# Neighbour counts in four column strips, and a branch ahead of the build

### What is the reference?

```python
h = relu(layernorm(x));  x = x + segment_sum(h[src], dst) @ W.T + b
h = tanh(relu(layernorm(x)) @ W_in + b_in)
deg = clip(segment_sum(ones, dst), 1.0)[:, None]
for _ in range(12):
    agg = segment_sum(h[src], dst) / deg
    diff = tanh(gelu(agg @ W1 + b1) @ W2 + b2)
    h = h + (diff - decay * h) * dt
x = x + h
```

### What does the change do?

Seven matmuls of 128 stationary columns, one behind each block, become seven of 32 columns in four strips of TensorE's columns, issued together at block 2 of the next tile. Block j goes to strip j mod 4, so its counts lie in row 32 (j mod 4) + j // 4 of the bank. The maximum and the reciprocal work on all 128 rows, and two transfers write the counts to memory where one did. TensorE's branch for overflowing edges stands ahead of the build, runs the build's handshakes without its products, and the separate counting and summing inside it are gone.

```diff
-        def degrees(k, j):
+        def degrees(k):
             rows = HALF if k == KT - 1 else P
-            return nc.tensor.matmul(DEG, sum_in_row[j][0:rows, :], adj_block(k, j)[0:rows, :], start=False,
-                                    stop=True, skip_group_check=True)
+            for j in range(J):
+                column = DEG_COLUMNS * (j % DEG_TILES)
+                last = nc.tensor.matmul(DEG[column:column + DEG_COLUMNS, :],
+                                        sum_in_row[j // DEG_TILES][0:rows, 0:DEG_COLUMNS], adj_block(k, j)[0:rows, :],
+                                        start=False, stop=True, skip_group_check=True, tile_position=(0, column))
+            return last
...
                 read_flag(pe, "pe")
+                with overflowed(pe, "pe"):
+
+                    for k in range(KT):
+                        pe.wait_ge(s_soh, k + 1)
+                        pe.wait_ge(s_doh, (k + 1) * len(LAYERS))
+                        for j in range(J):
+                            wait(pe, s_bankfree, k * J + j + 1 - len(BUILD))
+                            nc.tensor.matmul(build_bank(k, j)[:, 0:WJ], eye, zeros[:, 0:WJ], start=True, stop=True)\
+                                .then_inc(s_mused, 1)
...
                         if k >= 1:
-                            degrees(k - 1, j)
+                            if j == 2:
+                                pe.wait_ge(s_bankfree, k * J)
+                                degrees(k - 1)
...
-            @block.tensor
-            def _(pe):
-                with overflowed(pe, "pe"):
-                    pe.sem_inc(s_ohused, 2)
...
-                    nc.tensor.matmul(DEG, one_column_g[:, 0:P], adj[:, 0:WJ], start=False, stop=True)
-                    for c in range(AHEAD):
-                        for k in range(KT - 1):
-                            sum_ahead(k, c)
...
-            rdeg_rows = rdeg[0:J, 0:WJ]
+            rdeg_rows = rdeg[:, 0:WJ]
...
-                        sp.dma_start(rdeg_dram.rearrange("(j m) -> j m", j=J), rdeg_rows).then_inc(s_rdegout, 16)
+                        for r in range(2):
+                            lo, hi = r * DEG_TILES, min((r + 1) * DEG_TILES, J)
+                            sp.dma_start(rdeg_dram[lo * WJ:hi * WJ].rearrange("(j m) -> j m", m=WJ), rdeg[r:(hi - lo - 1) * DEG_COLUMNS + r + 1:DEG_COLUMNS, 0:WJ])\
+                                .then_inc(s_rdegout, 16)
...
-                for j in range(J):
-                    last = degrees(KT - 1, j)
-                last.then_inc(s_degsum, 1)
+                degrees(KT - 1).then_inc(s_degsum, 1)
...
-                link(nc.vector.tensor_scalar(rdeg_rows, DEG[0:J, :], 1.0, None, ALU.max))
+                link(nc.vector.tensor_scalar(rdeg_rows, DEG, 1.0, None, ALU.max))
```

More of the change, by code:

```diff
@@ L342, in graph_layers_kernel @@
         DEG = ps[J][:, 0:WJ]
+        DEG_TILES, DEG_COLUMNS = 4, P // 4
         def bank_at(table, n):
@@ L374, in sum_ahead, with edge_rows, overflowed @@
                                  stop=(k == KT - 2 and h == 1))
+        EG = 400
+        assert E <= P * EG
+        onehot_dst = rdeg[:, 0:NP].bitcast(F16)
+        iota_dst = parts[:, 0:NP]
+        src_f, dst_f = state[:, 0:EG], state[:, EG:2 * EG]
+        src_g, dst_g = state[:, 2 * EG:3 * EG].bitcast(I32), state[:, 3 * EG:4 * EG].bitcast(I32)
+        onehot_src = state[:, 4 * EG:4 * EG + P].bitcast(F16)
+        iota_g = state[:, 4 * EG + P:4 * EG + P + P // 2].bitcast(F16)
+        def edge_rows(dram, tile):
+            full = E // EG
+            yield dram[0:full * EG].rearrange("(p c) -> p c", c=EG), tile[0:full, :]
+            if E > full * EG:
+                yield dram[full * EG:E].rearrange("(o c) -> o c", o=1), tile[full:full + 1, 0:E - full * EG]
+        g_fill, g_edges, g_iota, g_edge_f = sem("g_fill"), sem("g_edges"), sem("g_iota"), sem("g_edge_f")
+        s_oh, s_ohused, s_evac, s_rel = sem("s_oh"), sem("s_ohused"), sem("s_evac"), sem("s_rel")
+        g_twice, g_clean = sem("g_twice"), sem("g_clean")
+        N_GEDGES = 2 * len(list(edge_rows(src, src_g)))
+        def overflowed(eng, name):
+            return eng.If(FLAG[name] > 0)
         with nc.Block() as block:
@@ L755, in _, with products @@
                 read_flag(pe, "pe")
+                with overflowed(pe, "pe"):
[6 more added lines that the diff above has]
+                                .then_inc(s_mused, 1)
+                    pe.wait_ge(s_bankfree, KT * J)
+                    pe.sem_inc(s_ohused, 2)
+                    def products(k, c, start, stop):
+                        n = k * EG + c
+                        pe.wait_ge(s_oh, n + 1)
+                        for i in range(J):
+                            last = nc.tensor.matmul(ps[i][:, 0:WJ], onehot_src[:, ds((n % 2) * P, P)],
+                                                    onehot_dst[:, ds((n % 2) * NP + WJ * i, WJ)], start=start, stop=stop)
+                        last.then_inc(s_ohused, 1)
+                        return last
+                    with pe.Fori(0, KT) as k:
+                        pe.wait_ge(s_evac, k + 1)
+                        products(k, 0, True, False)
+                        with pe.Fori(1, EG - 1) as c:
+                            products(k, c, False, False)
+                        products(k, EG - 1, False, True)
+                    pe.wait_ge(s_evac, KT + 1)
+                    pe.wait_ge(g_twice, 16)
+                    pe.wait_ge(g_clean, 4)
                 pe.wait_ge(s_hi0, 1)
@@ L774, in _ @@
                                 sum_ahead(k - 1, c)
[L777 to L801, removed]
             @block.sync
@@ L812, in _ @@
                     sp.wait_ge(g_twice, 16)
+                    sp.wait_ge(s_mused, (2 * KT - 1) * J)
                     sp.dma_start(x1_all, x_dram[:, :]).then_inc(g_xback, 16)
@@ L821, in _ @@
                     pool.memset(dst_g, 0).then_inc(g_fill, 1)
-                    pool.memset(one_column_g, 0.0).then_inc(g_ones, 1)
-                    pool.wait_ge(g_ones, 1)
-                    pool.memset(one_column_g[:, P:P + 1], 1.0).then_inc(g_ones, 1)
                     pool.wait_ge(s_xback, 16)
@@ L859, in _ @@
                         last.then_inc(s_evac, 1)
-            @block.tensor
-            def _(pe):
-                with overflowed(pe, "pe"):
-                    pe.sem_inc(s_ohused, 2)
[L866 to L886, removed]
-                        for j in range(J):
-                            nc.tensor.matmul(DEG, one_column_g[:, P - j:2 * P - j], adj[:, ds(k * NP + j * WJ, WJ)],
-                                             start=False, stop=False)
-                    nc.tensor.matmul(DEG, one_column_g[:, 0:P], adj[:, 0:WJ], start=False, stop=True)
-                    for c in range(AHEAD):
-                        for k in range(KT - 1):
-                            sum_ahead(k, c)
-                    pe.wait_ge(g_twice, 16)
-                    pe.wait_ge(g_xback, 16)
+                    dve.wait_ge(s_rel, KT)
+                    dve.wait_ge(s_ohused, 2 + KT * EG)
+                    for one_hots in (*src_oh, *dst_oh):
+                        nc.vector.memset(one_hots, 0.0).then_inc(g_clean, 1)
+                    dve.wait_ge(g_xback, 16)
             LAST = STEPS - 1
@@ L971, in _ @@
                         sp.wait_ge(s_rdeg, 1)
-                        sp.dma_start(rdeg_dram.rearrange("(j m) -> j m", j=J), rdeg_rows).then_inc(s_rdegout, 16)
+                        for r in range(2):
+                            lo, hi = r * DEG_TILES, min((r + 1) * DEG_TILES, J)
+                            sp.dma_start(rdeg_dram[lo * WJ:hi * WJ].rearrange("(j m) -> j m", m=WJ), rdeg[r:(hi - lo - 1) * DEG_COLUMNS + r + 1:DEG_COLUMNS, 0:WJ])\
+                                .then_inc(s_rdegout, 16)
                     if c == 6:
-                        sp.wait_ge(s_rdegout, 16)
+                        sp.wait_ge(s_rdegout, 32)
                         sp.dma_start(rdeg[:, :], rdeg_dram.rearrange("(a n) -> a n", a=1).broadcast_to([P, NP]))\
```

### What did one profiled run look like?

How to read it: one execution, slowest core, us unless ns; L and a number is a source line. 1 busy time by engine, 2 the same in 40 slices (tenths; PEclk the granted TensorE clock), 3 DMA queues, 4 the chain that set the end, 5 groups by cost and what they waited for, 6 DMA issues and landing times.

```text
span 1245.2 us, 20166 instructions
## 1 busy us (share of the span) xinstructions
PE 1195.3 (96%) x8512; PEld 702.7 (56%) x8512; DVE 828.2 (67%) x1502; ACT 311.1 (25%) x616; POOL 58.4 (5%) x48
## 2 busy tenths in 40 slices
PE   3679999999999999999999999999999999999997
PEld 2556665655555555555555555555555555555555
DVE  8999997856656566566565655665656656566556
ACT  5567773421111111111111211111111111111112
POOL 9530000000000000000000000000000000000000
PEclk8669998999999999999999999999999999999999
DMA  4000002010000000000000000000000000000100
GB/s 137 2 2 2 1 2 69 31 67 1 1 1 1 1 1 1 1 1 1 1 1 1 2 1 1 1 1 1 1 1 1 2 1 1 1 1 1 53 24 29
DMA packets 10510, 13.89 MB, mean 11 GB/s; under 512 B 1226, under 2 KB 9074, under 8 KB 10036
## 3 DMA queue, kind: packets, MB, share of 16 engines
q1 hardware_dynamic: 7024, 10.94, 2.5%
q10 hardware_dynamic: 3396, 1.65, 0.5%
HBM read 7.70 MB, written 4.89 MB: 10 GB/s over the span
## 4 chain that ended last, share of the span: by engine, by line
PE 84%; DVE 13%; issue 2%; ACT 1%; DMA 0%; SPq 0%; DVEq 0%
PE psum L998 57%; PE psum L1069 8%; PE psum L1079 7%; PE psum L764 4%; PE psum L372 3%; PE psum L366 3%; DVE adj L598 2%; DVE work L1345 1%; DVE adj L574 1%; DVE work L1339 1%; DVE work L1373 1%; DVE work L1326 1%; DVE agg L1320 1%; DVE work L1352 1%; DVE state L1375 1%
## 5 line engine op out<-in xcount | busy, mean ns | idle before, releaser
L998 PE MATMUL psum<-adj,parts 128*128 128x384 f16 (+5 forms) x4312 | 835.0, 350 | 0.0
L998 PEld LDWEIGHTS psum<-adj,parts 128*128 128x128 f16 x4312 | 417.4, 98 | 363.8 <-issue 0.7
L1188 ACT ACTIVATE work<-work 128x512 f32<-128x512 f32 (+2 forms) x85 | 49.2, 579 | 581.6 <-DVE work L1352 581.6
L1320 DVE TENSOR_TENSOR agg<-psum,rdeg 128x512 f32<-128x512 f32 (+3 forms) x85 | 52.4, 617 | 207.7 <-PE psum L998 206.4
L1183 ACT ACTIVATE work<-psum,b_col,gelu_scale 128x512 f32<-128x512 f32 (+3 forms) x170 | 112.5, 711 | 233.7 <-PE psum L1069 233.7
L1079 PEld LDWEIGHTS psum<-w_half,work 128*128 128x128 f16 x1800 | 106.5, 98 | 23.9 <-issue 11.7
L1345 DVE SCALAR_TENSOR_TENSOR work<-work,mlp_scale 128x512 f16<-128x512 f32 (+3 forms) x170 | 115.0, 677 | 5.2
L1079 PE MATMUL psum<-w_half,work 128*128 128x128 f16 x1800 | 114.9, 220 | 3.4 <-DVE work L1345 2.7
L1069 PE MATMUL psum<-work,w_half 128*128 128x512 f16 (+3 forms) x510 | 109.2, 350 | 1.9 <-DVE work L1326 1.1
L1339 DVE TENSOR_SCALAR work<-work,mlp_scale 128x512 f16<-128x512 f32 (+3 forms) x170 | 75.5, 444 | 40.3 <-PE psum L1079 38.9
L534 ACT ACTIVATE adj<-psum 128x448 f16<-128x448 f32 x175 | 91.9, 544 | 36.7 <-PE psum L764 36.5
(11 more groups left out here) (180 smaller groups left out, 657.1 us busy)
## 6 DMA issues: line engine op xcount, KB each, us to landing
x_scratch<-parts SPq DMA_DIRECT2D x1, 1600.0 KB, 5.2
parts<-x_scratch SPq DMA_DIRECT2D x1, 1600.0 KB, 6.5
rdeg<-rdeg_scratch SPq DMA_DIRECT2D x1, 1568.0 KB, 7.1
x_scratch<-parts SPq DMA_DIRECT2D x4, 256.0 KB, 2.2
parts<-x_scratch SPq DMA_DIRECT2D x1, 896.0 KB, 8.3
parts<-in_x ACTq DMA_DIRECT2D x3, 256.0 KB
parts<-in_x ACTq DMA_DIRECT2D x4, 192.0 KB
out<-parts SPq DMA_DIRECT2D x3, 256.0 KB
```

What stands on the lines that cost most here:

```text
L998: last = nc.tensor.matmul(bank[:, 0:n_columns], parts[:, at:at + D], adj[:, k * NP + K0[c] * P:k * NP + K0[c] * P + n_columns], start=(k = ...
```

### How long did it take before?

| | |
|---|---|
| time, median of 3 runs | 1247.58 us (1246.98 to 1247.74) |
| profiled execution: time, span | 1247.46 us, 1245.2 us |
| TensorE busy, share of the span | 1195.3 us, 96% |
| VectorE busy | 828.2 us, 67% |
| ScalarE busy | 311.1 us, 25% |
| granted clock, 100 to 200 us | 1.00 |
| granted clock, 200 to 225 us | 0.86 |
| TensorE and VectorE busy, 100 to 125 us | 25.00 and 25.00 us |

### What was expected?

VectorE was taken to bound the build, and its bias pieces and jump the first product: 4.5 us earlier, put at 4.6 us for all after a little for the clock, so 1247.58 gives 1243.0 us; range 1240.0 to 1245.3.

### What happened to the run time?

The kernel with the change takes 1242.70 us (median of five runs; 1247.58 before), 0.4% faster. The profiled execution took 1242.7 us with a span of 1241.0 us, against 1245.2 before.

A forecast was written before the change was run, and what follows sets the result against it.

The forecast's parts named there:

- VectorE bounds the build once TensorE has less to do: In the build: TensorE's tile falls to about 4.0 us, VectorE needs 4.91, so only some 3 us is gained at its end.
- the low clock in the build: TensorE, waiting in every tile, falls to the low clock: 8 us a tile, about 1270 us; slower had chance 0.04.
- Four strips run at once, seven counts in two slots: In each tile of the build: seven counts cost two slots, so TensorE's tile falls from 5.02 to about 4.0 us.
- The standstill of 2.7 us is the skipped branch, and moving it takes it away: TensorE behind the build, before 205.76: about 2.7 us, moved to where TensorE waits for one-hots anyway.
- The slow products behind the standstill are its price: Seven counts behind the build: 2.79 us at supposed half clock, shrinking to about 0.5 us with the change.
- VectorE's tail caps the gain: Behind the build: bias pieces end at 203.85, so VectorE's first sum starts near 206.0 though TensorE could be 8 us ahead.
- VectorE's jump costs about 2 us, the first product starts 4.5 us earlier, and the clock takes a little: Behind the build: first product near 206.8 instead of 211.35, a little counted for the clock, 4.6 us for all.
- VectorE's jump free: Behind the build: if VectorE's own skipped branch cost nothing, the kernel would take 1240.5 us.
- With serial counts it would still be about 1244 us: In the build: if the four strips ran one after another, the kernel would still take about 1244 us.

### Why was the prediction right?

The kernel became 4.9 us faster (1247.58 to 1242.70 us, ratio 0.9958, interval 0.9943 to 0.9972); 1243.0 was predicted. The main cause: TensorE is done with the build and what follows it sooner, without the standstill of its skipped branch and with the seven counts behind the build in 0.56 us instead of 2.79. It is then 8.6 us ahead when it takes up the first layer's further sums (201.51 against 210.10; 8 us were forecast): 2.7 us from a build that ends earlier, 2.9 from the standstill, 0.8 from the four last sums and 2.2 from the counts. But it must wait for VectorE, whose bias pieces and own jump let the first product start at 205.74 instead of 211.35. Of these 5.6 us, 1.3 are lost again to a clock that fell in the wait, and 4.35 us are left at the second chunk's product and to the end.

- *VectorE bounds the build once TensorE has less to do.* Right. Its pace a tile stayed near 4.9 us, TensorE's went from 5.02 to the same, the build's last product started 2.7 us earlier (199.85 instead of 202.55; some 3 us were forecast), and the last four sums could follow it at 200.18 us. In these waits, a few tenths of a microsecond each, the clock did not fall (granted 1.00 from 100 to 200 us), so the way to a slower kernel that the prediction named, the low clock in the build, did not come about.
- *Four strips run at once, seven counts in two slots.* Right: 0.49 us a tile, against 1.3 us at full width. That makes a tile's work on TensorE about 4.2 us (an estimate, 5.02 less the 0.8 us saved) and not 4.0, which changes nothing here, since VectorE's 4.92 us bound it.
- *The standstill of 2.7 us is the skipped branch, and moving it takes it away.* Right as to its place: with the strips alone and the branch left behind the build, the standstill is there (2.85 us); with the branch ahead it is gone. That the jump costs nothing ahead of the build was too simple: there TensorE's first product of the build comes at 79.11 instead of 76.77. The shorter tiles make this up before the end; with full-width counts 1.6 us of it are still there at the end of the build, and VectorE's end is put off by as much. The Trainium skill, "Runtime: NRT & Kernel Launch", section "Instruction fetch mechanics", says that a taken branch out of the loaded pages makes the engine fetch the target first; the traces show the standstill, not the fetch.
- *The slow products behind the standstill are its price.* Right for the kernel before, where the granted clock was 0.56 from 205 to 210 us: with the branch moved and the counts left at full width the clock stayed at 1.00, and the same seven counts took 1.50 us instead of 2.79. But the price is not fixed: with the strips alone the four sums behind a standstill of 2.85 us still ran at the full clock (0.93 us, against 1.68 before), and the low clock came later.
- *VectorE's tail caps the gain.* Right, and the experiments show it: with both parts and 8 bias operations left out of that tail, the first product came 2.34 us earlier and the kernel took 1238.82 us (a probe, since the biases then enter three times). With only one of the parts the same cut brought nothing (1242.30 us with the jump alone, 1242.66 with the strips alone).
- *VectorE's jump costs about 2 us, the first product starts 4.5 us earlier, and the clock takes a little.* Two sizes were off, and they offset each other; that the forecast came within 0.3 us is luck. The jump cost 1.17 us (the idle time ahead of VectorE's first sum; no run moved VectorE's branch, so its cause is a reading), and the first product came 5.6 us earlier; the clock took 1.3 us net, as ten products ran in 3.94 us instead of 2.32. Either size put right by itself would have given some 1242.0 or 1244.4 us, still within the range. The sum slipped besides: it names a loss to the clock, yet goes from 4.5 us to 4.6, and with VectorE's jump free, 2 us less, it gives 1241.0 and not 1240.5. With the wait filled by 15 idle products the granted clock stayed at 1.00, the ten took 2.32 us, and the kernel took 1240.82 us.
- *With serial counts it would still be about 1244 us.* The idea was right, the gain forecast for it too small: with the jump alone and full-width counts it took 1242.17 us, and the second chunk's product came 4.4 us earlier than before. The first product came 4.0 us earlier; the rest is again the clock, for which the forecast had no term here: TensorE came later, did not wait and kept the upper level (3.28 us from the first product to the second chunk's, against 3.74 before and 5.00 with both parts).

The two parts do not add: the strips alone took 1242.33 us, the jump alone 1242.17, both 1242.70. Each alone brings the whole gain, since behind either the next limit is near. The second part pays only when VectorE's tail is shorter as well: then the second chunk's product started at 206.72 us with both parts, at 210.78 with the jump alone and at 210.23 with the strips alone, and both parts gave 1238.82 us.

### What carries over to other kernels?

Before adding up what two savings on one engine bring, find when the other engine's input will be there: the end is the later of two tails, and a lead beyond that is worth nothing. A lead that ends in a wait can even cost something, when TensorE's clock falls in it; fill the wait, or shorten the tail that it waits for. An engine's skipped branch belongs where that engine waits, but look for its price there too.

### What did the runs show of the hardware?

- A skipped branch held TensorE for 2.7 to 3.0 us behind the build, and put its first product off by 2.3 to 2.8 us ahead of it (79.11 to 79.53 instead of 76.77). VectorE stood still for 1.17 us at its own skipped branch in every variant where it didn't wait for TensorE anyway; that the branch is the cause there was not tested.
- Two waits of 1.76 and 1.47 us, with one product of 0.39 us between, ended with TensorE at the lower of its two levels (1.2 GHz): the products behind them came 0.43 us apart instead of 0.22. One wait of 1.07 us in the same place, with VectorE's bias work shortened, did not do it, nor did waits of about 0.3 us in every tile of the build (granted 1.00 from 100 to 200 us). When the clock falls differs: behind a standstill of 2.73 us the four sums took 1.68 us, behind one of 2.85 us, with the strips alone, 0.93 us, and the low clock came after them. Each is one profiled execution. The Trainium skill, "TensorE: Matmul & The Clock Gate", section "What's actually happening", has activity release the clock and idling throttle it; these runs agree, at 1.00 with the wait filled and 0.67 without.
